# Row maxima of a cross-attention in three bf16 parts, gated scores in other banks, and new orders: a one-core decoder layer

## The chip, the core and the metric

The program runs on one core of a Trainium2 chip. The metric is device time in microseconds (us). The kernel before has a median of 259.57 us over 3 runs (258.29 to 259.60). A difference of about 0.5% either way is what a measurement of this kernel can tell from no change.

The core's engines each work through a list of instructions in order and meet at semaphores: TensorE (PE; its weight loads are PEld), VectorE (DVE), ScalarE (ACT), GpSimd (POOL), and the queue that issues most transfers (SP).

## What is computed

One decoder layer on 16 sequences of 128 positions and 128 channels, in float32. Three parts, each added to the residual x:

```
x = x + gated_linear_attention(layernorm(x))        # 4 heads, chunks of 64, decay gates, rms norm, silu gate
x = x + cross_attention(layernorm(x), ctx)          # 16 heads of depth 8, 120 keys for each sequence
x = x + x + experts(layer_norm(x))                  # top 1 of 8 experts, 256 slots each, gelu (the experts keep their residual)
```

The change touches mostly the second part. For a sequence it computes

```
scores = (q @ wq.T + bq) (ctx @ wk.T + bk).T / sqrt(8)     # by head, 128 queries x 120 keys
attn   = softmax(scores)                                    # the row maximum is taken off ahead of exp
out    = attn (ctx @ wv.T + bv)
```

In the first part, the gated scores are the products of gated queries and keys within a chunk of 64, masked to be causal.

## The kernel before

The 16 sequences go in 8 groups of 2. All groups run through the same chain of steps, and several groups are under way at once. What each engine does next is written out by hand in five tables, `ORDER_PE`, `ORDER_ACT`, `ORDER_DVE`, `ORDER_POOL` and `ORDER_SP` (L42 to L91). A token such as `s0:3` is step `s0` of group 3, and `play` (L111) issues the steps of a table one by one, with the waits that each step holds. So an instruction whose wait isn't over holds up all that stands behind it on its engine. When all groups are done, the tokens go to a table in memory (`slots`), and the eight experts read them back from it.

The steps of a group on PE, in the order of the data: `xt` (transposes of the normed x), `z`, `v`, `gg`, `qk` (projections), `sc` (gated scores), `o`, `ms` (mean of squares by a product), `wo`; then for the cross-attention `kv` (keys and values), `xt2`, `q`, the scores below, `pv`, `pt`, `ot`, `xo`; then `zt`, `lg`, `rk` for the router.

The scores are kept in four PSUM banks, `W` (`bank_w`), and they are made twice. For sequence b of a group:

1. `s0` or `s1` (L584): for each of four tiles of 4 heads one product of 32 rows, queries on partitions, 4 x 120 scores in a bank.
2. `r0` to `r3` on DVE (L1031): the negated row maxima, two reductions for a sequence, into `max_neg`.
3. `t0` or `t1` (L607): the scores again, transposed, keys on partitions, 16 products of 32 rows into the same banks.
4. `m0` or `m1` (L595): a float32 transpose of `max_neg` into bank `K`; `mo0` or `mo1` on DVE (L1039): it is spread out into `max_own` so that each of 4 heads has a part of its own.
5. `ta0` or `ta1` (L618): four products of a matrix of ones with `max_own`, 512 columns each in float32, that add the negated maxima onto the transposed scores.
6. `e0`, `e1` (or `e2`, `e3`) on ACT (L870): exp of the banks into `prob`, two instructions for a sequence.

All four banks are taken by one name, "W": `take` waits until what used it last is over. `s1` of a group can start only when `e1` is done, and `s0` of the next group only when `e3` is done.

The gated scores `sc`, the output `o` and the mean of squares `ms` use banks `G0` and `G1`, as the projections of all groups do. Keys and values of a group (`kv`) use bank `K`.

Products of a matrix of ones, `warm`, stand between the steps as filler: 39 by `fa` (L706, into bank 3 of `W`), 84 by `fd` (L711, into `G0`), and 20 ahead of the experts (L750). They compute nothing that is used.

Each POOL step that scatters rows (`sc` in `ORDER_POOL`, L401) and each expert's return (L434) first runs a tiny multiplication, `carry` (L398), that the next one waits for. The scatter of group 0 also waits until all of `slots` has been filled with defaults by eight transfers of the SP queue (`init`, L286).

## Time and profile before

| | us |
|---|---|
| median of 3 runs | 259.57 |
| the profiled execution | 258.9 |
| its span, first to last instruction | 257.1 |
| PE busy | 229.0 |
| DVE busy | 153.6 |
| ACT busy | 137.0 |
| POOL busy | 108.1 |

The span is what the trace shows; the profiled execution's own time is 1.8 us longer. Busy time of PE holds the filler too. A row of a timeline or of a table by line names the source line, the engine, what is written and read, the shapes, and in brackets what ended the idle time before it.

### The profile page before, as it was taken

Reading aid. Unit: us, or ns where it says so; the run is one execution under the profiler, and the core shown is the slowest. Engines: PE = TensorE matmul, PEld = TensorE weight load, DVE = VectorE, ACT = ScalarE, POOL = GpSimd, SP = SyncE. Lnnn points to the kernel's source line nnn. Section 1 sums busy time; section 2 is a strip of 40 time slices with the busy share of each in tenths; the row PEclk is TensorE's granted clock in tenths of the full one; section 3 lists DMA queues with packets and bytes.
Section 4 is the critical chain, followed back from the end, with each engine's and each line's share of the span. In section 5 each row is a group of like instructions: output and inputs, shape, how many; then the busy total and the mean of one; then the engine's idle time right before and its main releaser. Section 6 shows DMA issues by size and latency. Waiting matters only on the chain.

```text
span 257.1 us, 6159 instructions
## 1 busy us (share of the span) xinstructions
PE 229.0 (89%) x2351; PEld 154.5 (60%) x2361; DVE 153.6 (60%) x424; ACT 137.0 (53%) x299; POOL 108.1 (42%) x152
## 2 busy tenths in 40 slices
PE   1989999999999899997998978999999986999980
PEld 0457656657666566764674846555655442799970
DVE  2357887778787978963896977854682430022130
ACT  2467756868774575765668674545326120744410
POOL 0164171214302445618322619484163563045654
PEclk9999999999999999999999999999999999999996
DMA  6970000000000630593000001101020122930100
GB/s 223 313 251 23 19 1 3 0 3 3 19 3 3 188 121 4 146 237 111 21 3 4 3 0 41 46 21 41 3 67 3 47 78 74 231 79 29 33 16 32
DMA packets 14476, 16.31 MB, mean 63 GB/s; under 512 B 1585, under 2 KB 11187, under 8 KB 14448
## 3 DMA queue, kind: packets, MB, share of 16 engines
q1 hardware_dynamic: 13168, 13.05, 17.6%
q0 software_dynamic: 1280, 2.87, 3.2%
q8 instruction: 19, 0.31, 0.5%
q14 instruction: 9, 0.07, 0.1%
HBM read 9.88 MB, written 6.32 MB: 63 GB/s over the span
## 4 chain that ended last, share of the span: by engine, by line
PE 67%; issue 11%; POOL 5%; DMA 5%; DVE 4%; ACT 4%; SPq 2%; POOLq 0%; DVEq 0%
PE bank_g L711 7%; PE bank_w L732 5%; PE bank_w L584 5%; PE bank_w L607 5%; PE bank_w L618 5%; PE bank_m L637 4%; DMA ctx_g<-in_ctx_t 3%; PE bank_k L743 3%; PE bank_k L541 3%; PE bank_g L530 2%; PE bank_g L519 2%; PE bank_w L706 2%; PE bank_g L503 2%; ACT prob L870 2%; PE bank_m L743 2%
## 5 line engine op out<-in xcount | busy, mean ns | idle before, releaser
L870 ACT ACTIVATE prob<-bank_w 120x1024 f32<-120x1024 f32 x32 | 31.3, 1020 | 21.0 <-PE bank_w L618 21.0
L1031 DVE TENSOR_REDUCE max_neg<-bank_w 128x8 f32<-128x960 f32 x32 | 35.5, 1150 | 5.4 <-PE bank_w L584 5.3
L344 POOL TENSOR_TENSOR og_t<-o_work 128x512 f32<-128x512 f32 x8 | 10.2, 1277 | 31.4 <-ACT o_work L841 31.4
L338 POOL TENSOR_TENSOR silu<-g_sb,g_sig 128x512 f32<-128x512 f32 x8 | 10.3, 1286 | 24.7 <-ACT g_sig L823 24.7
L711 PE MATMUL bank_g<-warm 128*128 128x512 bf16 x77 | 19.7, 379 | 0.6 <-issue 0.3
L411 POOL DMA_INDIRECT slots<-rows,to_slot x16 | 16.4, 1025 | 5.6 <-issue 5.1
L607 PE MATMUL bank_w<-q_nat,k_own 32*120 32x128 f32 x512 | 18.4, 280 | 0.0
L584 PE MATMUL bank_w<-k_own,q_nat 32*128 32x480 f32 x128 | 17.4, 613 | 0.7 <-ACT prob L870 0.4
L618 PE MATMUL bank_w<-max_own,ones 32*120 32x512 f32 x128 | 17.4, 612 | 0.3 <-DVE max_own L1039 0.3
L607 PEld LDWEIGHTS bank_w<-q_nat,k_own 32*120 32x120 f32 x512 | 15.3, 177 | 2.5 <-issue 1.3
L637 PEld LDWEIGHTS bank_m<-prob,v_aug 120*18 120x18 f32 x512 | 13.0, 98 | 5.9 <-issue 5.6
L637 PE MATMUL bank_m<-prob,v_aug 120*18 120x128 f32 x512 | 16.3, 274 | 0.2 <-issue 0.2
L374 POOL TENSOR_SCALAR y<-x,mv,rs 128x128 f32<-128x128 f32 x16 | 13.3, 836 | 6.8 <-ACT rs L793 6.5
L399 POOL TENSOR_TENSOR pool_pause<-mh 128x1 f32<-128x1 f32 x16 | 3.1, 195 | 30.9 <-DVE silu L1130 13.1
L332 POOL TENSOR_TENSOR z_sp<-z_rel,z_ln 128x256 f32<-128x256 f32 x8 | 5.9, 735 | 24.1 <-ACT z_ln L806 24.1
L361 POOL TENSOR_TENSOR k_own<-k_nat,shapes 128x960 f32<-128x960 f32 x8 | 14.8, 1850 | 2.0 <-ACT k_nat L846 2.0
L732 PE MATMUL bank_w<-tok_t,wi_e 128*128 128x256 f32 x64 | 15.2, 381 | 0.1
L1039 DVE TENSOR_TENSOR max_own<-bank_k,shapes 128x512 f32<-128x512 f32 x16 | 11.0, 688 | 6.0 <-PE bank_k L595 5.8
L900 ACT ACTIVATE tok_t<-bank_g,early 128x256 f32<-128x256 f32 x8 | 4.5, 564 | 15.8 <-PE bank_g L725 15.7
L732 PEld LDWEIGHTS bank_w<-tok_t,wi_e 128*128 128x128 f32 x64 | 11.5, 190 | 1.5 <-ACT tok_t L900 0.3
L907 ACT ACTIVATE hid<-bank_w 128x512 f32<-128x512 f32 x16 | 9.5, 597 | 5.3 <-PE bank_w L732 5.2
L711 PEld LDWEIGHTS bank_g<-warm 128*128 128x128 bf16 x84 | 7.9, 100 | 7.2 <-issue 1.1
(148 smaller groups left out, 527.3 us busy)
## 6 DMA issues: line engine op xcount, KB each, us to landing
slots<-empty SPq DMA_DIRECT2D x8, 258.0 KB, 7.0
wi_e<-in_wi SPq DMA_DIRECT2D x8, 256.0 KB, 6.4
wo_e<-in_wo SPq DMA_DIRECT2D x8, 256.0 KB, 6.5
o_work<-slots SPq DMA_DIRECT2D x8, 130.0 KB, 3.4
out<-rows SPq DMA_DIRECT2D x8, 128.0 KB, 2.0
att<-slots SPq DMA_DIRECT2D x8, 128.0 KB, 2.7
ctx_g<-in_ctx_t SPq DMA_DIRECT2D x8, 120.0 KB, 2.7
x_all<-in_x SPq DMA_DIRECT2D x1, 768.0 KB, 8.8
```

Source lines behind the costliest of these rows:

```text
L361: pool.tensor_tensor(k_own[par][:, :, :, :], k_nat[par][:, :, :].unsqueeze(2).to_broadcast([P, GROUP, PER, KEYS]), S("own_head").unsqueeze ...
L374: op = pool.tensor_scalar(y[:, b, :], x2[par][:, b, :], mv3[:, s, 0:1], rs3[:, s, 0:1], ALU.subtract, ALU.mult)
L411: pool.indirect_dma_start(out=slots, out_offset=bass.IndirectOffsetOnAxis(ap=to_slot[par][:, b:b + 1], axis=0), in_=rows[par][:, b, :], in ...
L584: mm = pe.matmul(W[:, i, 0:PER * KEYS], q_nat[par][rows_i, b * L:(b + 1) * L], k_own[par][rows_i, b, :, :].rearrange("p h k -> p (h k)"), ...
L607: pe.matmul(W[0:KEYS, i, j * L:(j + 1) * L], k_own[par][rows_i, b, j, :], q_nat[par][rows_i, b * L:(b + 1) * L], start=(j == 0), stop=False)
L618: mm = pe.matmul(W[0:KEYS, i, :], ones[rows_i, :], max_own[b][rows_i, :, :].rearrange("p h t -> p (h t)"), start=False, stop=True)
L637: mm = pe.matmul(M[TILE * i:TILE * i + PAIR, (2 * b + u) * L:(2 * b + u + 1) * L], v_aug[g % 3][:, b, h, :], prob[b][:, h, :], start=(j == ...
L711: pe.matmul(G0[:, :], warm[:, 0:P], warm[:, :], start=True, stop=True)
L732: mm = pe.matmul(W[:, 2 * (e % 2) + i // 2, (i % 2) * CAPACITY:(i % 2 + 1) * CAPACITY], wi_e[:, e, i * P:(i + 1) * P], tok_t[e % 2][:, :], ...
L743: mm = pe.matmul((K, M)[e % 2][:, c * D:(c + 1) * D], hid[e % 2][:, i, c * P:(c + 1) * P], wo_e[:, e, i, :], start=(i == 0), stop=(i == HT ...
L870: act.activation(prob[b][:, 8 * u:8 * u + 8, :].rearrange("p h t -> p (h t)"), W[0:KEYS, 2 * u:2 * u + 2, :].rearrange("p a t -> p (a t)") ...
L1031: dve.tensor_reduce(max_neg[b][:, 2 * u:2 * u + 2, 0:PER], W[:, 2 * u:2 * u + 2, 0:PER * KEYS].rearrange("p a (h k) -> p a h k", h=PER), A ...
```

## The change

Six things change at once.

**Maxima in three parts.** The negated maxima of both sequences of a group are cut into three bf16 parts that add up to them, by four small DVE instructions (`hs`). Two bf16 products with an identity (`m`, one step for a group in place of `m0` and `m1`) turn them into bank `K`, one DVE copy (`mo`) makes a bf16 tile `max_t16`, and `ta0`, `ta1` add them with 16 bf16 products of 128 columns for a sequence, each with a selector matrix `pick` that takes the rows of one head's three parts. `s1` now stands ahead of `t0` in all groups: both sequences' maxima are taken first, then come both transposed halves.

**Banks.** `sc`, `o` and `ms` of groups 0 and 1 go to banks 0 and 1 of `W`, and `kv` of groups 1 and 2 to bank 3 of `W`. The four banks now have a name each, and the score steps wait for all four.

**Loads.** The first load of constants holds 391 of its 1159 columns; the other 768 follow as a load of their own behind x of group 1. The rest of x comes in two loads.

**GpSimd.** The `carry` multiplications and their waits are gone.

**Filler.** 16 products ahead of the steady part in place of 39, 69 in place of 84 at the end of the groups; they now wait for their bank as other steps do. The 20 ahead of the experts stay.

**Orders.** All five tables are written anew.

The diff, cut to its core (the tables by one line each):

```
-    fa:0 fa:1 fa:2 fa:3 fa:4 fa:5 fa:6 fa:7 xt:0 fa:8 fa:9 z:0 v:0 fa:10 xt:1 fa:11 fa:12 kv:0 z:1 qk:0 fa:13 fa:14
+    wp:0 fg:0 fg:1 fg:2 fg:3 fg:4 fg:5 xt:0 fh:0 fh:1 z:0 v:0 xt:1 fk:0 fk:1 fk:2 gg:0 qk:0 kv:0 z:1 kv:1 sc:0 v:1
...
-    we:0 init:0 rest:0 ctx:0 we:1 ctx:1 init:1 init:2 ctx:2 init:3 ctx:3 ctx:4 ctx:5 ctx:6 init:4 we:2 we:3 we:4
+    rest:0 ctx:0 sh:0 ctx:1 rest:1 init:0 init:1 ctx:2 init:2 init:3 init:4 init:5 init:6 init:7 ctx:3 we:0 ctx:4
...
+        def take_scores():
+            for signal, count in sorted({free_when[b] for b in SCORE_BANKS if b in free_when}, key=lambda f: f[0].name):
+                nc.tensor.wait_ge(signal, count)
...
+        def late_half(g):
+            return (W[:, 0, :], W[:, 1, :]) if g < EARLY_GROUPS else (G0[:, :], G1[:, :])
...
+        def kv_bank(g):
+            return (W[:, 3, :], "W3") if KV_FIRST <= g < KV_END else (K[:, :], "K")
...
             load_x(0, 0, GROUP)
-            sp.dma_start(early[:, :], early_d).then_inc(N["early_in"], 16)
+            sp.dma_start(early[:, 0:FIRST_W], early_d[:, 0:FIRST_W]).then_inc(N["early_in"], 16)
+            load_x(1, GROUP, 2 * GROUP)
+            sp.dma_start(early[:, FIRST_W:EARLY_W], early_d[:, FIRST_W:EARLY_W]).then_inc(N["proj_in"], 16)
...
             def sc(g):
                 par = g % 2
-                after(pool, N["carried"], g)
                 if g == 0:
                     pool.wait_ge(slots_set, 16 * EXPERTS)
...
-                carry()
...
+            def setp(i):
+                pool.wait_ge(N["shapes_in"], 16)
+                pool.tensor_copy(pick[:, :, :], S("own_row").unsqueeze(2).to_broadcast([P, PER, KEYS])
+                                 ).then_inc(N["pick_set"], 1)
...
+            def max_tile(b, i, j, to):
+                rows_i = slice(TILE * i, TILE * (i + 1))
+                return pe.matmul(to[0:KEYS, j * L:(j + 1) * L], pick[rows_i, j, :],
+                                 max_t16[rows_i, b * L:(b + 1) * L], start=False, stop=(j == PER - 1))
...
+            def m(g):
+                if g == 0:
+                    pe.wait_ge(N["shapes16_set"], 1)
+                pe.wait_ge(N["parts_set"], g + 1)
+                take("K")
+                for b in range(GROUP):
+                    mm = pe.matmul(K[:, b * L:(b + 1) * L], max16[:, b, :, :].rearrange("p i r -> p (i r)"),
+                                   S16("ident"), start=True, stop=True)
+                mm.then_inc(N["mt_done"], 1)
+                until("K", N["mo_set"], g + 1)
...
-                    for i in range(TILES):
-                        rows_i = slice(TILE * i, TILE * (i + 1))
-                        mm = pe.matmul(W[0:KEYS, i, :], ones[rows_i, :],
-                                       max_own[b][rows_i, :, :].rearrange("p h t -> p (h t)"),
-                                       start=False, stop=True)
+                    if b == 0:
+                        pe.wait_ge(N["mo_set"], g + 1)
+                    for j in range(PER):
+                        for i in range(TILES):
+                            mm = max_tile(b, i, j, W[:, i, :])
...
+            def hs(g):
+                def part(k):
+                    return max16[:, :, :, k * PER:(k + 1) * PER]
...
+                dve.wait_ge(N["max_set"], 4 * g + 4)
+                after(dve, N["mt_done"], g)
+                dve.tensor_copy(part(0), max_neg[:, :, :, :]).then_inc(N["split_step"], 1)
+                dve.wait_ge(N["split_step"], 3 * g + 1)
+                dve.tensor_tensor(max_rest[:, :, :, :], max_neg[:, :, :, :], part(0), ALU.subtract
+                                  ).then_inc(N["split_step"], 1)
+                dve.wait_ge(N["split_step"], 3 * g + 2)
+                dve.tensor_copy(part(1), max_rest[:, :, :, :]).then_inc(N["split_step"], 1)
+                dve.wait_ge(N["split_step"], 3 * g + 3)
+                dve.tensor_tensor(part(2), max_rest[:, :, :, :], part(1), ALU.subtract).then_inc(N["parts_set"], 1)
+
+            def mo(g):
+                dve.wait_ge(N["mt_done"], g + 1)
+                after(dve, N["t_done"], 2 * g)
+                dve.tensor_copy(max_t16[:, :], K[:, 0:T]).then_inc(N["mo_set"], 1)
```

Three places show how the orders move. The first is PE from the first scores of group 0 (`s0:0`) on. Before:

```order
L584 MATMUL bank_w<-k_own,q_nat 128x480 x4
L530 MATMUL bank_g<-o_work,shapes 128x512
L481 MATMUL bank_g<-xn_t,early 128x256 x2
L489 MATMUL bank_g<-xn_t,early 128x256
L490 MATMUL bank_g<-xn_t,early 128x256
L595 MATMUL bank_k<-early,max_neg 128x128
L607 MATMUL bank_w<-q_nat,k_own 120x128 x16
L455 MATMUL bank_g<-early,xn 128x128 x2
L618 MATMUL bank_w<-max_own,ones 120x512 x4
L541 MATMUL bank_k<-wo_g,og_t 128x128 x4
L503 MATMUL bank_g<-q_blk,kk 128x128 x8
L584 MATMUL bank_w<-k_own,q_nat 128x480 x4
```

The same place now, where L611 is the scores, L616 the transposed scores, L642 the turn of the maxima and L621 the product that adds them:

```order
L611 MATMUL bank_w<-k_own,q_nat 128x480 x4
L480 MATMUL bank_g<-early,xn 128x128 x2
L520 MATMUL bank_g<-xn_t,early 128x256
L521 MATMUL bank_g<-xn_t,early 128x256
L489 MATMUL bank_g<-xn_t,w 128x256
L611 MATMUL bank_w<-k_own,q_nat 128x480 x4
L535 MATMUL bank_g<-q_blk,kk 128x128 x8
L574 MATMUL bank_k<-wo_g,og_t 128x128 x4
L616 MATMUL bank_w<-q_nat,k_own 120x128 x16
L642 MATMUL bank_k<-shapes,max 128x128 x2
L621 MATMUL bank_w<-max_t,pick 120x128 x16
```

The second scores (second row of L584 or L611) stood behind the first sequence's last product and now stand ahead of both transposed halves; `ms:1` (L530) and `gg:2` (L481), which stood behind `s0:0`, are issued earlier than this piece now.

The second place is DVE at the maxima of group 0. Before, from `r0:0` on:

```order
L1031 TENSOR_REDUCE max_neg<-bank_w 128x2x4 x2
L999 TENSOR_SCALAR g_sb<-bank_g 128x512
L1039 TENSOR_TENSOR max_own<-bank_k,shapes 128x512
L973 TENSOR_TENSOR kk<-bank_g,e_neg 128x2x2x64
L977 SCALAR_TENSOR_TENSOR q_blk<-bank_g,shapes,e_pos 128x4x64 x2
```

Now, from `r2:0` on (L1074 is the reduction, L1086 to L1093 the four steps of the split, L1098 the copy):

```order
L1074 TENSOR_REDUCE max_neg<-bank_w 128x8 x2
L1086 CAST max<-max_neg 128x8x4
L1088 TENSOR_TENSOR max_rest<-max_neg,max 128x32
L1091 CAST max<-max_rest 128x8x4
L1093 TENSOR_TENSOR max<-max_rest,max 128x8x4
L1054 TENSOR_TENSOR x<-bank_k,x_all 128x256
L973 BN_STATS st<-x 128x6 x2
L975 MEMSET pause 128x1
L977 BN_AGGR mv<-st 128x2 x2
L1098 CAST max_t<-bank_k 128x256
```

Between the split and the copy stands `x1` of group 1 (L1054 with its statistics). In groups 0, 1, 2 and 6 an `x1` stands at this place, in the other groups other steps or none.

The third place is the SP queue where `slots` gets its defaults. Before, the last four of the eight transfers (L288) stand around the first output (L299, `st:0`):

```order
L294 DMA ctx_g<-in_ctx_t 128x240 x4
L288 DMA slots<-empty 128x2x258
L302 DMA wi_e<-in_wi 128x512
L303 DMA wo_e<-in_wo 128x512
L302 DMA wi_e<-in_wi 128x512
L303 DMA wo_e<-in_wo 128x512
L302 DMA wi_e<-in_wi 128x512
L303 DMA wo_e<-in_wo 128x512
L299 DMA out<-rows 128x2x128
L288 DMA slots<-empty 128x2x258 x2
L294 DMA ctx_g<-in_ctx_t 128x240
L288 DMA slots<-empty 128x2x258
```

Now all eight (L314) stand behind the loads of x, around the third load of the context (L320):

```order
L320 DMA ctx_g<-in_ctx_t 128x240
L297 DMA x_all<-in_x 128x1024
L314 DMA slots<-empty 128x2x258 x2
L320 DMA ctx_g<-in_ctx_t 128x240
L314 DMA slots<-empty 128x2x258 x6
L320 DMA ctx_g<-in_ctx_t 128x240
L328 DMA wi_e<-in_wi 128x512
L329 DMA wo_e<-in_wo 128x512
```

No transfer of defaults waits behind an output any more.

## Rows read from the trace of the kernel before

**Rows 1.** The page: span, and busy time of each engine with its share.

```profile
span 257.1 us, 6159 instructions
PE 229.0 (89%) x2351; PEld 154.5 (60%) x2361; DVE 153.6 (60%) x424; ACT 137.0 (53%) x299; POOL 108.1 (42%) x152
```

**Rows 2.** The line of the score products: ns, first and last start.

```profile
L584 PE MATMUL bank_w<-k_own,q_nat x128: 561/598/665, 37.3 to 188.6; 32*128 32x480 f32 x128
```

**Rows 3.** Stretches: length, busy PE, PEld, DVE, ACT, POOL; clock, DMA, GB/s.

```profile
37.30:188.60 151.30, 142.25 (x1754) 93.49 (x1757) 114.17 (x280) 95.23 (x205) 63.30 (x80) 1.00 0.16 45
115.00:120.00 5.00, 3.12 (x70) 2.17 (x68) 0.84 (x2) 2.54 (x8) 4.54 (x6) 1.00 0.45 163
188.60:211.60 23.00, 21.53 (x204) 11.54 (x199) 11.07 (x43) 6.30 (x15) 11.89 (x22) 1.00 0.14 44
```

**Rows 4.** Stretches, filler of L711 alone: length, busy PE, PEld; clock, DMA.

```profile
37.30:188.60 151.30, 7.19 (x28) 2.90 (x32) 1.00 0.16 45
```

**Rows 5.** Timeline, one score loop of a sequence: start, us, engine, line, idle before.

```profile
55.84 1.09 PE L584 MATMUL bank_w<-k_own,q_nat 32*128 32x480 f32 x8
...
56.98 2.23 DVE L1031 TENSOR_REDUCE max_neg<-bank_w 128x8 f32<-128x960 f32 x2 [0.88 <-PE bank_w L584]
...
59.64 1.15 PE L607 MATMUL bank_w<-q_nat,k_own 32*120 32x128 f32 x32
...
59.74 0.69 DVE L1039 TENSOR_TENSOR max_own<-bank_k,shapes 128x512 f32<-128x512 f32 x1 [0.53 <-PE bank_k L595]
...
60.61 1.04 PE L618 MATMUL bank_w<-max_own,ones 32*120 32x512 f32 x8
...
61.71 1.94 ACT L870 ACTIVATE prob<-bank_w 120x1024 f32<-120x1024 f32 x2 [1.06 <-PE bank_w L618]
```

**Rows 6.** By line: count, busy us, mean ns, idle before.

```profile
L618 PE MATMUL bank_w<-max_own,ones 32*120 32x512 f32 x128 | 17.4, 612 | 0.3 <-DVE max_own L1039 0.3
...
L1039 DVE TENSOR_TENSOR max_own<-bank_k,shapes 128x512 f32<-128x512 f32 x16 | 11.0, 688 | 6.0 <-PE bank_k L595 5.8
...
L595 PE MATMUL bank_k<-early,max_neg 128*128 128x128 f32 x16 | 4.9, 304 | 2.6 <-DVE max_neg L1031 2.6
```

**Rows 7.** Timeline at the last ranks: bf16 products, then small DVE steps.

```profile
211.03 0.17 PE L698 MATMUL bank_m<-hot,shapes 128*128 128x8 bf16 x1
211.03 0.10 PEld L699 LDWEIGHTS bank_m<-tiles_before,shapes 128*128 128x128 bf16 x1
211.06 0.17 PE L699 MATMUL bank_m<-tiles_before,shapes 128*128 128x8 bf16 x1
211.26 0.17 DVE L1113 TENSOR_TENSOR r_own<-bank_m,hot 128x16 f32<-128x16 f32 x1
211.47 0.17 DVE L1118 TENSOR_REDUCE to_slot<-r_own 128x2 uint32<-128x16 f32 x1
```

**Rows 8.** Timeline of SP, POOL and PE around the first scatter.

```profile
105.16 1.01 SPq L288 DMA_DIRECT2D slots<-empty  x2
114.14 0.19 POOL L399 TENSOR_TENSOR pool_pause<-mh 128x1 f32<-128x1 f32 x1 [6.91 <-DMA slots<-empty]
119.69 0.67 PE L464 MATMUL bank_g<-xn_t,w 128*128 128x256 f32 x2 [1.88 <-DVE o_work L1005]
```

**Rows 9.** Timeline of the first ten us, on DVE and PE.

```profile
3.38 0.49 DVE L927 BATCH_NORM_STATS2 st<-x_all 128x6 f32<-128x128 f32 x2 [1.72 <-DMA x_all<-in_x]
5.48 0.79 PE L713 MATMUL bank_w<-early 16*128 16x128 f32 x2 [5.48 <-DMA early<-in_early]
6.20 3.59 PE L706 MATMUL bank_w<-warm 128*128 128x512 bf16 x8
9.59 0.61 PE L455 MATMUL bank_g<-early,xn 128*128 128x128 f32 x2
```

**Rows 10.** Timeline of POOL at the last scatter.

```profile
211.81 0.20 POOL L399 TENSOR_TENSOR pool_pause<-mh 128x1 f32<-128x1 f32 x1 [1.55 <-DVE to_slot L1118]
212.53 1.10 POOL L411 DMA_INDIRECT slots<-rows,to_slot  x1 [0.52 <-issue]
```

275 lines of the change are left out of this document (139 added, 136 removed).

## The prediction

> **What bounds the kernel now.** I read the page first, then stretches, the line of the score products, one score loop in the timeline, and the places where a wait ends late. The page [rows 1] says that PE is busy for 229.0 of 257.1 us, and the next engine, DVE, for 153.6. The line of the scores [rows 2] gives the pace: sixteen sets of them, two for a group, lie between 37.3 and 188.6, with about 0.6 us of the last set's own length at the end, so 150.7 us for 15 steps, 20.1 us a group. In that stretch [rows 3] PE is busy for 142.3 of 151.3 us (94%), of which 7.2 are filler [rows 4]; so 135.1 us are real work, 9.0 are idle. DVE is busy for 114.2 (75%), ACT for 95.2.
>
> A second thing could set the pace: the four score banks. One loop of a sequence [rows 5] runs from the scores at 55.84 to the end of the exp at 61.71 + 1.94 = 63.65, so 7.8 us, and two make 15.6 us a group. That is 4.5 us under the pace: the loop alone doesn't bound the middle; PE's queue does, by making each step of the loop wait its turn. The end [rows 3] is another matter: from 188.6 to 211.6 PE is filled up, and the last group's chain sets the time. Behind 211.6 come the experts, whose products don't change.
>
> **The change part by part.** The sums are against the profiled execution (span 257.1, 1.8 more around it, 258.9 in all; the median shown, 259.6, is 0.7 above).
>
> *Adding the maxima.* L618 takes 17.4 us for 16 sequences [rows 6], so 1.09 each: four tiles of 512 columns side by side. Now there are 16 bf16 products of 128 columns. The trace has no such product. Nearest row: the transposed scores are 16 products of the same tile shape in float32, 32 records in 1.15 us [rows 5], 0.036 a record; bf16 is one record each, so 16 x 0.036 = 0.58. From below, small bf16 products with their loads follow each other at 0.03 (211.03 to 211.06, [rows 7]), 0.48 in all; from above, loads of 0.10 in single file give 1.6. I take 0.55, by the row of the same shape: 16 x 0.54 = 8.6 us of PE less (9.8 to -8.2).
>
> One rule speaks against that. The row first: t's records stand 0.036 apart [rows 5]. The Trainium skill ("TensorE: Matmul & The Clock Gate", section "Wait — 56ns, not 53.3ns?") says that without hardware decode each matmul costs about 62 ns of the sequencer whatever its size; by it 16 products would be 0.99 us and the saving only 1.6 us in all. The trace disagrees with it already for 32 products in a row.
>
> *Turning the maxima.* Sixteen float32 transposes, 4.9 us [rows 6], become eight pairs of bf16 products. Between 0.06 (two at 0.03) and 0.61 (no change) a pair; I take 0.25, a load of 0.10 and a last product of 0.17 [rows 7]: 8 x 0.25 = 2.0, saving 2.9 us. On PE then 11.5 us less, of which 15/16, 10.8 us, are in the stretch from 37.3 to 188.6.
>
> How much of it comes through? PE was busy 94% there, so most; but DVE (75% now, 114/140 = 81% then) and the loop stand close behind, and every in-order queue loses something. I take seven tenths, **7.5 us** (bounds 0 and 12).
>
> *DVE.* Out go 16 spreadings, 11.0 us [rows 6]. In come 8 copies of half the width, at half to all of 0.69, say 0.4 each, 3.2 us; and 32 small dependent steps, 0.21 from one start to the next (211.26 to 211.47, [rows 7]), 6.7 us. Sum 9.9, about 1 us less: nothing on the path.
>
> *The loop in the banks.* Now scores and maxima twice first: 2 x (1.14 to the first reduction + 2.23) = 6.74; split 4 x 0.21 = 0.84; turn 0.53 as now (reductions end at 59.21, the spreading starts at 59.74); copy 0.4; to the product 0.18; product 0.55 and 0.06 to exp; exp 1.94; t1 0.05 + 1.15, product 0.55, 0.06, exp 1.94 [rows 5, 7]. Together 15.0 against 15.6: **-0.6 us** in the last group, where it is the path (bounds -3 and +2.5, as the orders put router steps of earlier groups between the two reductions and between the two exps, and in front of the last `pv`). In the other groups it is under the pace. What is new is a wait on both sequences: `ta0` can't start before `r3` and `mo`, and behind `mo` stand `mk` and `xn2` on DVE.
>
> *Filler.* 123 products become 85. They stand where PE waits anyway, so their absence alone gains nothing, and costs nothing as long as the granted clock stays where it is (1.00 in all stretches of [rows 3]). Only in front of the first transpose do they delay work, next.
>
> *Start.* The first reduction on x starts at 3.38, and early constants let PE start at 5.48 [rows 9]; these are 391 columns instead of 1159 now. x took the queue up to 3.38 and the constants the 2.1 us behind it; a third of them is 0.7, so PE starts at 4.1, 1.4 earlier. Behind that, eight fillers take 3.59 us, 0.449 each, and the transpose stands at 9.59. Six take 2.69, 0.9 less. **-2.3 us** (-3 to -0.5: `v`, `gg`, `qk` now wait for a second load, which is behind x of group 1 only). The reductions and norm of the first x don't wait behind the small product on ACT any more; that isn't the last to come, as fillers still cover it. The scores of groups 0 and 1 in other banks free `G0` and `G1` for projections earlier; `s0:0` then waits for banks 0, 1 and 3 of the score banks, from which `lm:1` and `gr:1` read last, both ahead of `s0:0`'s own input `q:0` on ACT or early on DVE. I cost it at nothing (-2 to +1).
>
> *Defaults of the slots.* POOL waits 6.91 us up to 114.14 for the last transfers of defaults, which SP issued only at 105.16, behind the first output [rows 8]. Behind POOL's wait stands the gate of group 5; so PE sits idle until 119.69, and it is busy only 3.12 of the 5 us from 115 [rows 3]. Now all eight transfers are issued early. **-1.9 us**, PE's idle time (0 to -6.9: POOL's whole wait).
>
> *`carry`.* At the last scatter [rows 10] the small multiplication takes 0.20, and 0.52 more pass until the transfer starts. There is one such place at the last scatter and one at the last return. I take 0.2 for each, **-0.4 us** (0 to -1.4).
>
> Sum: -7.5 - 0.6 - 2.3 - 1.9 - 0.4 = -12.7. Span 244.4, time **246.2 us**.
>
> **The rivals.**
>
> *A: PE's relief doesn't come through.* DVE and the score loop take the bound over. For it: in the busiest stretches several in-order queues wait for each other. Against: DVE has 25% idle. With two tenths of 10.8 passed, 2.2, the sum is -7.4, 251.5 us; without the slots' 1.9 it is 253.4.
>
> *B: more comes through.* All 10.8 us, and 4 for POOL's stall, 2 for the end: -10.8 - 2.6 - 2.3 - 4 - 0.4 = -20.1, so 238.8. For it: PE is 94% busy. Against: 9.0 us of idle time that stay somewhere.
>
> *C: the small products don't run at the pace of t.* If loads of 0.10 go in single file, 1.6 instead of 1.09, PE gains 8.2 on `ta` and loses 2.9: +5.3, of which 15/16 count fully, +5.0; with -0.6 - 2.3 - 1.9 - 0.4 this is -0.2, 258.7: the change would give nothing. At 0.99, by the page's price, the relief is 4.5, and the time some 251. Against: the rows of t.
>
> *D: slower, by the paired maxima.* `ta0` of a group waits for both sequences' maxima and for `mo`, and in groups 0, 1, 2 and 6 `x1` of the next group stands between split and `mo` on DVE. `x1` waits for `wo`, `wo` for POOL. If that is late by w, PE stands at `ta0` with its whole queue behind it, the banks are held, and exp of both sequences comes late. Seven group steps then cost 7w: from w = 12.7/7 = 1.8 us it eats up the gain, at 2.5 us the time is 246.2 + 17.5 = 263.7. For it: the loop had 4.5 us of slack a group, and now both sequences hang on one chain. Against: `wo` stands ahead of `m` on PE too, and DVE has time.
>
> *E: nothing of the stall was on the path, and the new orders put their own waits in:* within 0.5%, as C.
>
> **How the numbers follow.** The forecast, 241.5 to 250.5, has 0.60; A 0.14; B 0.12; C and E together 0.07; D 0.07. About 0.5%, 1.3 us, is what a measurement of this kernel can tell from no change. Faster by more: the forecast, A and B, 0.86. Within: C and E, 0.07. Slower: D, 0.07. The range goes from 238.0, which takes in most of B, to 254.5, which takes in A; left out are C, D, E and the rim of B, some 0.18.
>
> **What would show it.** In the profile after: `ta` at 0.5 to 0.6 us a sequence and PE's busy time some 11 us less for `m` and `ta`, besides the filler; 18.5 to 19 us between the scores of neighbouring groups; the first transpose at 7.3; no wait of POOL on the defaults; the small steps of the split at 0.2 apiece. The forecast is wrong if `ta` takes a microsecond, if DVE is the engine that PE waits for at each `ta0`, if the granted clock falls in the middle, or if the pace of the scores stays at 20.

## The result, and the profile after

The changed kernel takes **240.94 us** in the median (239.87 to 244.63), the kernel before, on the same chip, 261.02 (258.29 to 264.76). The ratio is 0.9256 (95% interval 0.9215 to 0.9297): 7.4% faster. Ratios here and below leave out executions more than 1.5% above the fastest of their kernel, which is why this one isn't just 240.94/261.02. The forecast was 246.2 with a range of 238.0 to 254.5, so the time lies in the range, but below the 241.5 at which the forecast itself ended and near rival B. The profiled execution took 242.51 us, its span is 240.5.

The page of the kernel after, first rows (busy time, share of the span, instructions), for [rows 1]:

```profile
span 240.5 us, 6341 instructions
PE 213.5 (89%) x2442; PEld 156.2 (65%) x2451; DVE 149.5 (62%) x447; ACT 136.3 (57%) x299; POOL 105.0 (44%) x136
```

The score products of the kernel after (ns, first and last start), for [rows 2]:

```profile
L611 PE MATMUL bank_w<-k_own,q_nat x128: 561/598/665, 31.5 to 168.3; 32*128 32x480 f32 x128
```

Its two stretches, from the first scores to the end of the last, and on to the last ranks, for [rows 3]:

```profile
31.50:168.90 137.40, 126.86 (x1740) 91.63 (x1744) 113.01 (x303) 90.84 (x200) 63.25 (x75) 0.96 0.11 33
168.90:191.80 22.90, 21.36 (x308) 13.47 (x312) 10.32 (x40) 8.42 (x17) 10.85 (x19) 1.00 0.14 46
```

The filler alone in the first of them, for [rows 4]:

```profile
31.50:168.90 137.40, 4.44 (x16) 1.79 (x19) 0.96 0.11 33
```

The first scores start 5.8 us earlier (31.5, before 37.3). Each group's `s0` is read off the same line: 31.5, 52.0, 69.9, 90.1, 110.6, 129.3, 147.6 and 164.4, so 19.0 us a group; before 37.3 to 179.2, 20.3. Between first and last `s0` 9.0 us went. From the last `s0` to the last slot index it takes 29.5 us (before 32.4), 2.9 less; from there to the end of the span 46.6 (before 45.5), 1.1 more. Together -5.8 - 9.0 - 2.9 + 1.1 = -16.6, the difference of the spans. The prediction had -2.3, -9.4, -0.6 and -0.4 in these places. So the middle met the forecast in its sum, in part by luck (see below), and the start and the tail gave more.

The rows by line of the new maxima (busy us, mean ns, idle before), for [rows 6]:

```profile
L621 PE MATMUL bank_w<-max_t,pick 32*120 32x128 bf16 x256 | 6.5, 216 | 0.8 <-DVE max_t L1098 0.8
L642 PE MATMUL bank_k<-shapes,max 128*128 128x128 bf16 x16 | 2.2, 218 | 2.3 <-DVE x L1054 1.9 <-ACT v_aug L897 0.3
...
L1086 DVE CAST max<-max_neg 128x32 bf16<-128x32 f32 x8 | 2.7, 333 | 0.3
L1088 DVE TENSOR_TENSOR max_rest<-max_neg,max 128x32 f32<-128x32 f32 x8 | 3.1, 384 | 0.3
L1091 DVE CAST max<-max_rest 128x32 bf16<-128x32 f32 x8 | 1.5, 186 | 0.3
L1093 DVE TENSOR_TENSOR max<-max_rest,max 128x32 bf16<-128x32 f32 x8 | 1.5, 192 | 0.3
L1098 DVE CAST max_t<-bank_k 128x256 bf16<-128x256 f32 x8 | 3.3, 411 | 1.9 <-PE bank_k L642 1.9
```

On PE 17.4 + 4.9 became 6.5 + 2.2: 13.6 us less, where 11.5 were expected. On DVE 11.0 became 12.1, where 9.9 were expected. Two of the four split steps are too long, 333 and 384 ns where their like take 186 and 192. The timeline shows which. Split and turn of group 0, with what POOL does beside it, and the first and second product rows that run at half pace (start, us, engine, line, idle before):

```profile
37.16 1.77 PE L535 MATMUL bank_g<-q_blk,kk 64*128 64x128 f32 x16 [0.59 <-ACT z_rel L846]
...
38.58 1.26 POOL L364 TENSOR_TENSOR silu<-g_sb,g_sig 128x512 f32<-128x512 f32 x1
38.87 1.78 PEld L574 LDWEIGHTS bank_k<-wo_g,og_t 128*128 128x128 f32 x8 [0.22 <-issue]
38.87 2.07 PE L574 MATMUL bank_k<-wo_g,og_t 128*128 128x128 f32 x8
38.98 0.90 DVE L1086 CAST max<-max_neg 128x32 bf16<-128x32 f32 x1
39.80 1.79 POOL L387 TENSOR_TENSOR k_own<-k_nat,shapes 128x960 f32<-128x960 f32 x1
39.92 1.72 DVE L1088 TENSOR_TENSOR max_rest<-max_neg,max 128x32 f32<-128x32 f32 x1
...
41.67 0.18 DVE L1091 CAST max<-max_rest 128x32 bf16<-128x32 f32 x1
41.89 0.19 DVE L1093 TENSOR_TENSOR max<-max_rest,max 128x32 bf16<-128x32 f32 x1
...
42.56 0.27 PE L642 MATMUL bank_k<-shapes,max 128*128 128x128 bf16 x2 [0.53 <-DVE x L1054]
```

Add start and length. The first step ends at 39.88, 0.04 us behind POOL's gate product (38.58 + 1.26 = 39.84); the second at 41.64, 0.05 behind POOL's keys (39.80 + 1.79 = 41.59). Behind POOL the steps take 0.18 and 0.19. So this split takes 3.1 us; that of group 1 takes 1.4, and the other six 0.82 to 0.89. The turn names `x1` (L1054) as what it waited for last: `wo` has left its result in bank `K`, which the turn needs, and `x1`, which empties it, stands behind the split on DVE. So the split holds the turn twice, by its operand and by its bank.

The granted clock was 1.00 in all of [rows 3]. In the kernel after it falls (stretches, columns as in [rows 3]):

```profile
35.00:40.00 5.00, 3.92 (x29) 2.96 (x30) 4.86 (x9) 2.72 (x8) 2.11 (x3) 0.75 0.02 3
40.00:45.00 5.00, 3.47 (x57) 2.74 (x57) 4.86 (x14) 1.33 (x3) 1.59 (x1) 0.84 0.00 0
45.00:50.00 5.00, 5.00 (x69) 4.03 (x70) 3.27 (x15) 2.00 (x4) 0.00 (x0) 0.72 0.00 0
...
95.00:100.00 5.00, 4.59 (x85) 4.04 (x85) 4.02 (x7) 0.00 (x0) 4.83 (x7) 0.66 0.01 3
...
200.00:205.00 5.00, 3.91 (x11) 2.87 (x12) 0.17 (x1) 3.01 (x4) 0.00 (x0) 0.66 0.91 231
```

0.75 or 0.66 of 5 us is a mean of stretches at the upper of the two levels, 2.4 GHz, and at the lower, 1.2: the set of 16 products at 37.16 takes 1.77 us, which takes 1.16 at full clock. Ahead of it PE had waited 1.22 us for the first reductions and 0.59 for ACT. Runs 7, 8 and 12 have the same two waits there and keep 1.00 from 35 to 40, so these waits alone don't decide it. The fall at 200 lies in the first expert's hidden products, where the end got its 1.1 us longer; run 7, which has no fall there, takes 45.1 us from the last slot index to the end of the span, against 46.6.

### The profile page after: what moved, and what is told of

Same layout as the page of the kernel before. It is cut to its first block, busy times and chain, and to the rows that moved or that the text cites. A ratio compares the mean times of both kernels' runs of the same rounds, so it can differ in the third digit from the quotient of the medians.

```text
span 240.5 us, 6341 instructions
## 1 busy us (share of the span) xinstructions
PE 213.5 (89%) x2442; PEld 156.2 (65%) x2451; DVE 149.5 (62%) x447; ACT 136.3 (57%) x299; POOL 105.0 (44%) x136
## 4 chain that ended last, share of the span: by engine, by line
PE 63%; DVE 17%; issue 7%; ACT 6%; DMA 3%; POOL 2%; POOLq 1%; SPq 0%; DVEq 0%; ACTq 0%
PE bank_w L774 6%; PE bank_g L749 6%; PE bank_m L680 5%; PE bank_w L616 5%; DVE max_neg L1074 5%; PE bank_w L611 3%; PE bank_m L785 3%; PE bank_k L785 3%; PE bank_g L499 3%; PE bank_g L510 2%; PE bank_g L535 2%; ACT prob L916 2%; PE bank_g L552 2%; PE bank_m L707 2%; PE bank_k L574 2%
## 5 line engine op out<-in xcount | busy, mean ns | idle before, releaser
L1074 DVE TENSOR_REDUCE max_neg<-bank_w 128x8 f32<-128x960 f32 x32 | 35.6, 1148 | 5.0 <-PE bank_w L611 5.0
L611 PE MATMUL bank_w<-k_own,q_nat 32*128 32x480 f32 x128 | 17.4, 612 | 3.0 <-DVE max_neg L1074 2.0
L616 PE MATMUL bank_w<-q_nat,k_own 32*120 32x128 f32 x512 | 18.4, 280 | 0.0
L616 PEld LDWEIGHTS bank_w<-q_nat,k_own 32*120 32x120 f32 x512 | 15.3, 178 | 2.7 <-ACT prob L916 1.1
L774 PE MATMUL bank_w<-tok_t,wi_e 128*128 128x256 f32 x64 | 16.6, 405 | 0.0
L680 PEld LDWEIGHTS bank_m<-prob,v_aug 120*18 120x18 f32 x512 | 13.7, 101 | 4.1 <-issue 3.7
L463 POOL DMA_INDIRECT out<-silu,place x8 | 7.8, 971 | 19.1 <-DVE silu L1186 17.9
L923 ACT ACTIVATE pv<-bank_m 128x512 f32<-128x512 f32 x8 | 4.8, 598 | 16.0 <-PE bank_m L680 16.0
L774 PEld LDWEIGHTS bank_w<-tok_t,wi_e 128*128 128x128 f32 x64 | 12.5, 205 | 1.9 <-ACT tok_t L946 0.3
L819 ACT ACTIVATE ve<-mv,eps_t 128x2 f32<-128x2 f32 x16 | 4.6, 288 | 13.0 <-DVE mv L977 13.0
```

What stands on the lines that cost most here:

```text
L611: return pe.matmul(to[:, 0:PER * KEYS], q_nat[g % 2][rows_i, b * L:(b + 1) * L], k_own[g % 2][rows_i, b, :, :].rearrange("p h k -> p (h k) ...
L616: pe.matmul(to[0:KEYS, j * L:(j + 1) * L], k_own[g % 2][rows_i, b, j, :], q_nat[g % 2][rows_i, b * L:(b + 1) * L], start=(j == 0), stop=False)
L680: mm = pe.matmul(M[TILE * i:TILE * i + PAIR, (2 * b + u) * L:(2 * b + u + 1) * L], v_aug[g % 3][:, b, h, :], prob[b][:, h, :], start=(j == ...
L774: mm = pe.matmul(W[:, 2 * (e % 2) + i // 2, (i % 2) * CAPACITY:(i % 2 + 1) * CAPACITY], wi_e[:, e, i * P:(i + 1) * P], tok_t[e % 2][:, :], ...
L1074: dve.tensor_reduce(max_neg[:, b, 2 * u:2 * u + 2, :], W[:, 2 * u:2 * u + 2, 0:PER * KEYS].rearrange("p a (h k) -> p a h k", h=PER), AX.X, ...
```

## The experiments

All ratios are to the kernel before, which ran beside each.

**1. The defaults of the slots alone, in the kernel before.**

```
-    we:0 init:0 ... init:3 ctx:3 ctx:4 ctx:5 ctx:6 init:4 we:2 we:3 we:4
-    st:0 init:5 init:6 ctx:7 init:7 we:5 ...
+    we:0 init:0 ... init:3 init:4 init:5 init:6 init:7 ctx:3 ctx:4 ctx:5 ctx:6 we:2 we:3 we:4
+    st:0 ctx:7 we:5 ...
```

> The kernel before, with the last four defaults of the slots issued directly behind the fourth on SP's queue, and nothing else moved past a wait. Theory (the term of the prediction): POOL's wait of 6.91 us up to 114.14 goes, and the 1.9 us that PE stood idle from 115 on go with it, so about 1.9 us of 259, a ratio near 0.993. Rival 1: POOL's whole wait was on the path, 6.9 us, ratio near 0.974. Rival 2: the wait is off the path, or the earlier transfers delay context that is needed at once: 0 or a little slower, ratio 1.00. In the trace the wait on the defaults must be gone in all three.

Measured: 260.0 us, ratio 0.999 (0.9935 to 1.0045). POOL's row at the first scatter has no wait in front of it now, for [rows 8]:

```profile
107.24 0.19 POOL L399 TENSOR_TENSOR pool_pause<-mh 128x1 f32<-128x1 f32 x1
```

And `s0` of group 4, which started at 120.3, starts at 118.4; up to group 3 the starts agree within 0.1. That is the 1.9 us of the prediction, in the place where it put them, and it is kept up to the last scores (186.7, before 188.6). The time doesn't show it: the profiled spans differ by 0.8 us, and the interval takes in a ratio of 1, while the 0.993 of the theory lies just outside.

**2. Earlier context alone, and 3. context with a part of the new start order, in the kernel before.**

```
-    we:0 init:0 rest:0 ctx:0 we:1 ctx:1 init:1
+    rest:0 ctx:0 ctx:1 we:0 init:0 we:1 init:1            (run 2)
-    xt:1 fa:11 fa:12 kv:0 z:1 qk:0 fa:13                  (PE)
+    xt:1 fa:11 fa:12 qk:0 kv:0 z:1 fa:13                  (run 3: this too)
-    n1:1 xn:1 setm:0 n1:2 scan:0 xn:2 qk:0 gc:0           (DVE)
+    n1:1 xn:1 setm:0 scan:0 qk:0 n1:2 xn:2 gc:0
-    v:0 p1:2 dec:0 za:1                                   (ACT)
+    v:0 dec:0 p1:2 za:1
```

> The kernel before, with the remaining constants and the context of groups 0 and 1 issued ahead of the first expert weights and the first default of the slots on SP's queue; the size of the first load stays. Theory (found in the trace after): the 3.6 us by which the first scores came nearer to the first transpose, unforeseen, are context and x that landed late, so that kv:0, standing ahead of qk:0 on PE, and the norm of the second x on DVE held everything behind them; with earlier context alone the first scores come 1.5 to 3.5 us earlier than 37.3, and the time falls by as much, ratio 0.986 to 0.994. Rival: the 3.6 us are the new orders of PE and DVE (qk:0 ahead of kv:0): first scores at 37 as before, ratio 1.00.

> The kernel before with the earlier context of an earlier run (first scores at 35.8 there, 37.3 before) and, beside it, the first projections of q and k ahead of the keys and values of the context on PE, the first scan and q and k on DVE ahead of the norm of the third x, and the exponentials of the decay ahead of that norm's root on ACT. Theory: the 3.6 us of the start that the prediction didn't foresee are 1.5 us of context and the rest is this order: first scores at 33.5 to 34.7. Rival: the rest lies elsewhere (banks, the order behind the first scores of the gated attention): first scores at 35 or later. The time itself follows by at most as much, which other disturbances of this kernel, some 1%, can cover.

Measured: run 2 has 260.1 us, ratio 0.9984 (0.9947 to 1.0021), the first scores at 35.8. Run 3 has 261.04, ratio 1.0058 (1.0016 to 1.0100), the first scores at 37.8. So context is worth 1.5 us at the first scores, which the time of run 2 doesn't show, and the piece of the order that I thought worth the rest costs 2.0. The row that says why, from the timeline of PE in run 3:

```profile
18.42 0.89 PE L481 MATMUL bank_g<-xn_t,early 128*128 128x256 f32 x3 [1.34 <-ACT z_rel L801]
```

`gg` of group 0 stands behind `z` of group 1, whose result lies in the projections' banks until ACT has read it. ACT does that 1.4 us later than before (17.82, before 16.39), since the root of the third norm stands ahead of it and waits for `n1:2`, which the edit put later on DVE. In the kernel after the keys of groups 1 and 2 and the gated scores of groups 0 and 1 lie in the score banks. The theory of run 3 falls in this form: this piece of the new order, without the new banks, is worse than the old. The new banks weren't tried in the old order.

**4. The bf16 maxima alone, in the old orders and banks.**

```
+            def split(g, b):                    # directly behind the second reduction, 16 times
+                dve.tensor_copy(part(0), max_neg[b][:, :, :])
+                dve.tensor_tensor(max_rest[b][:, :, :], max_neg[b][:, :, :], part(0), ALU.subtract)
+                dve.tensor_copy(part(1), max_rest[b][:, :, :])
+                dve.tensor_tensor(part(2), max_rest[b][:, :, :], part(1), ALU.subtract)
-                    pe.transpose(K[:, 0:L], max_neg[b] ..., ident)
+                    pe.matmul(K[:, 0:L], max16[b] ..., S16("ident"))
-                    for i in range(TILES):      # ones with max_own, 512 columns
+                    for j in range(PER):        # pick with max_t16, 128 columns, 16 products
```

> The kernel before in its own orders and banks, with the maxima in three bf16 parts, each sequence by itself: split directly behind the second reduction (4 small steps, 16 times), one bf16 product for the turn, a copy of 128 columns, 16 selector products of 128 columns. Theory (the largest term of the prediction): PE's work falls by some 13 us (ta 1.09 to about 0.4, the turn 0.30 to 0.14), seven tenths or more come through: 7 to 10 us faster, ratio 0.96 to 0.973. Rival A: in the old orders DVE and the score loop take the bound over, and the new orders are what let the relief through: 0 to 2.5 us, ratio 0.99 to 1.00. Rival D: the four small steps stand in single file ahead of each turn and cost more than they give: above 1.00.

Measured: 271.77 us, ratio 1.0439 (1.0358 to 1.0519), **4.4% slower**. The rival of slower steps was right, and the theory, the prediction's largest term, fell for the old orders. By line, in this kernel: the turn of the maxima on PE with the idle time before it, and the four split steps.

```profile
L604 PE MATMUL bank_k<-shapes,max 128*128 128x128 bf16 x16 | 3.7, 231 | 17.5 <-DVE max L1059 11.7 <-DVE x L1017 4.4 <-issue 1.3
...
L1052 DVE CAST max<-max_neg 128x16 bf16<-128x16 f32 x16 | 4.8, 301 | 0.6
L1054 DVE TENSOR_TENSOR max_rest<-max_neg,max 128x16 f32<-128x16 f32 x16 | 7.3, 455 | 0.5
L1057 DVE CAST max<-max_rest 128x16 bf16<-128x16 f32 x16 | 5.4, 339 | 0.6
L1059 DVE TENSOR_TENSOR max<-max_rest,max 128x16 bf16<-128x16 f32 x16 | 4.4, 272 | 0.6
```

PE stands 17.5 us idle ahead of the turns, before 2.6 [rows 6]. The split steps are busy 21.9 us; alone one takes 0.17, so 64 take 10.9, and 11.0 are something else. A timeline of one split that shows it, with POOL's rows and the turn:

```profile
103.13 0.18 DVE L1052 CAST max<-max_neg 128x16 bf16<-128x16 f32 x1
103.14 0.75 POOL L335 TENSOR_TENSOR z_sp<-z_rel,z_ln 128x256 f32<-128x256 f32 x1 [5.19 <-ACT z_ln L815]
103.34 0.58 DVE L1054 TENSOR_TENSOR max_rest<-max_neg,max 128x16 f32<-128x16 f32 x1
...
103.85 1.78 POOL L364 TENSOR_TENSOR k_own<-k_nat,shapes 128x960 f32<-128x960 f32 x1
103.95 1.71 DVE L1057 CAST max<-max_rest 128x16 bf16<-128x16 f32 x1
...
105.70 0.20 DVE L1059 TENSOR_TENSOR max<-max_rest,max 128x16 bf16<-128x16 f32 x1
...
105.95 0.23 PE L604 MATMUL bank_k<-shapes,max 128*128 128x128 bf16 x1 [2.40 <-DVE max L1059]
```

The first cast starts ahead of POOL's sum and takes 0.18. The subtraction then waits out that sum (103.92, POOL 103.89), the second cast POOL's keys (105.66 and 105.63), and PE waits with them.

**5. The same without the split.** The reductions write one bf16 part; all keys of a row are shifted by the same rounded maximum.

```
-                    dve.tensor_reduce(max_neg[b][:, 2 * u:2 * u + 2, :], ...)
-                    if u == 1:
-                        split(g, b)
+                    dve.tensor_reduce(max16[b][:, 2 * u:2 * u + 2, 0:PER], ...)
```

> The old orders and banks with bf16 maxima once more, but the split is left out: the two reductions of a sequence write bf16 maxima at once, in one part instead of three (each row's scores are shifted by one rounded maximum, the same for all its keys). Turn, copy of 128 columns and selector products stay. Theory: what made the bf16 maxima 4.4% slower in the old orders is the split, four dependent steps (0.84 us, up to 3.6 where POOL's products run beside them) that stand directly between the second reduction and the turn, 16 times; without it the relief of PE comes through: 7 to 12 us faster than the kernel before, ratio 0.955 to 0.975. Rival 1: it is the products or the lower granted clock (0.95 in the mean) that make the old orders slow, not the split: ratio 1.03 to 1.045. Rival 2: the old orders take no relief, because other waits take over: ratio 0.99 to 1.01.

Measured: 252.77 us, ratio 0.9741 (0.9666 to 0.9816). That fits the theory, though the interval reaches past its 0.975, and neither rival. By the ratios 18.1 us lie between this run and the one before it, and the turn on PE has its old wait again:

```profile
L602 PE MATMUL bank_k<-shapes,max 128*128 128x128 bf16 x16 | 3.6, 224 | 2.6 <-DVE max L1038 2.6
```

So the products give 2.6% in the old orders, about 6.7 us, and the split takes that back and 11.4 more. It costs 18.1/16 = 1.1 us for each sequence. Not all of that is waiting. PE has the same 2489 product records in both runs, busy for 229.3 us in run 4 and 220.9 here, at mean granted clocks of 0.953 and 0.976: 8.4 us of busy time go with the lower clock, which came and went with the split. How much of the 18.1 us is the clock, how much the four steps themselves and how much POOL beside them, no run in the old orders shows.

**6. All parts but orders, banks, `carry` and filler.** The kernel of run 4, with the smaller first load and SP's issues as in the kernel after (but the rest of x in one load).

```
+            sp.dma_start(early[:, 0:FIRST_W], early_d[:, 0:FIRST_W])
+            load_x(1, GROUP, 2 * GROUP)
+            sp.dma_start(early[:, FIRST_W:EARLY_W], early_d[:, FIRST_W:EARLY_W])
+    rest:0 ctx:0 sh:0 ctx:1 init:0 init:1 ctx:2 init:2 ... init:7 ctx:3 we:0 ctx:4
```

> As the run before (maxima in three bf16 parts in the old PE, DVE, ACT and POOL orders and banks), and beside it the smaller first load, SP's issues in the order of the changed kernel. Theory: the parts are nearly additive: 7 to 10 for the maxima, 2.3 for the first load, 1.5 to 3.5 for context, 1.9 for the defaults: 12 to 16 us, ratio 0.94 to 0.955; what is left to the changed kernel (0.926) are the new orders, the banks, carry and filler, 4 to 8 us. Rival: the parts aren't additive, since the relieved PE waits at the same places whichever of them is taken: within 2 us of the better single one, ratio 0.96 or more, and nearly all of the gain needs the new orders.

Measured: 271.37 us over four executions (267.88 to 272.39) against 260.84; no ratio is on record, but all four lie above the longest of the kernel before (263.16). The scores start 1.6 us earlier than in run 4 (35.9 against 37.5) and end 1.6 earlier, and the profiled spans differ by 1.6. So with the split in the way 1.6 us came through of the 5.7 or more that the theory had for the loads and the defaults. The rival was right that the parts aren't additive, but not in its number: it had no case for slower.

**7 to 10. From the kernel after: unchanged, float32 maxima, one first load, more filler.**

```
8:  -  dve.tensor_copy(part(0), ...) and the three steps behind it
    +  max_own spread out twice a group; four float32 products of 512 columns a sequence; orders and banks as after
9:  -  early[:, 0:FIRST_W] first, the rest of it behind the second x
    +  sp.dma_start(early[:, :], early_d)
10: -  EXPERT_FILLER = 20          +  EXPERT_FILLER = 30
    -  z:3 s1:0 sc:2               +  z:3 fk:0 fk:0 fk:0 fk:0 fk:0 fk:0 s1:0 fk:0 fk:0 fk:0 sc:2
```

> The changed kernel once more, unaltered, as the measure for the three that run beside it: ratio to the kernel before near 0.926 by every theory, with the granted clock below 1.0 between 37 and 50, 95 and 100, and 200 and 205 us if these dips belong to the kernel and not to one execution.

Measured: 240.5 us, ratio 0.9255 (0.9198 to 0.9312). The clock falls again between 40 and 50, to 0.69 and 0.62 of the two stretches, this time behind a wait of 2.06 us at the turn of group 0:

```profile
41.90 0.37 PE L642 MATMUL bank_k<-shapes,max 128*128 128x128 bf16 x2 [2.06 <-DVE x L1054]
```
```profile
40.00:45.00 5.00, 2.35 (x21) 1.84 (x22) 4.83 (x16) 1.75 (x4) 0.94 (x1) 0.69 0.00 0
```

Between 95 and 100 and between 200 and 205 it is 1.00 here. So the first dip came in both executions (and in runs 9 to 11), and the other two come and go: the kernels of runs 10 and 11 have one near 95, those of runs 9, 11 and 12 one near 200.

> The changed kernel in its own orders, banks and loads, with the maxima back in float32: two float32 transposes a group, two spreadings on DVE in place of four split steps and a copy, and one float32 selector product of 512 columns for each tile. Theory: PE gets 13 us of work back, of which seven tenths or more count: 7 to 11 us slower than the changed kernel, ratio to the kernel before 0.955 to 0.97. Rival: the orders and the banks made the gain, and the maxima were beside other work: under 2 us slower, ratio 0.926 to 0.934.

Measured: 249.97 us, ratio 0.9616 (0.9557 to 0.9675). 3.6% between the two, 9.4 us of 260: the theory. The profiled execution with float32 maxima kept the clock at 1.00 from 35 to 50, so the 9.4 us are what is left of the relief after run 7's fall there. In the new orders the bf16 maxima are worth what the prediction said (7.5 and 0.6) and a little more. Orders, banks, loads, defaults and `carry` together give 3.8%, 10.0 us, where the prediction had 2.3 + 1.9 + 0.4 = 4.6.

> The changed kernel with the early constants in one load again, ahead of the second x. Theory (a term of the prediction, 1.4 of its 2.3 us; the other 0.9 are two fillers, which stay out here): the first product starts 1.4 us later, near 5.5, the first scores at about 33, and the time is 1.4 us longer, ratio to the changed kernel 1.006. Rival 1: the projections wait for other things anyway, 0. Rival 2: the later x of group 0's neighbour is held back too, up to 2.3 us.

Measured: 244.0 us, ratio 0.9389 (0.9331 to 0.9447); first product at 5.56, first scores at 32.7 (30.9 in run 7). The ratio to run 7 is 1.0145, 3.5 us, and with both intervals 1.4 to 5.6: the smaller load is worth its 1.4 us at least. The first scores show 1.8 of it, and the two profiled executions, at mean clocks of 0.977 and 0.976, lie 2.35 us apart (242.06 and 239.71). The other four of run 9 have 0.962 to 0.964; whether the lower clock belongs to the load is open.

> The changed kernel with filler products where PE stood idle before the granted clock fell: 30 in place of 20 ahead of the experts, six ahead of the second scores of group 0 and three behind them. Theory: the clock stays at 1.0 between 37 and 50 and between 200 and 205, products there take half as long, and 2 to 4 us are gained, ratio to the changed kernel 0.983 to 0.992. Rival 1: PE wasn't the bound in those stretches, so the clock costs nothing: 1.00. Rival 2: the filler delays the products behind it by more than the clock gives back: 1 to 3 us slower.

Measured: 239.53 us, ratio 0.9185 (0.9106 to 0.9265), which can't be told from run 7. In the profiled execution, the longest of its four, the clock stayed at 1.00 from 195 to 205, but was 0.91 and 0.75 from 40 to 50: PE was busy for 2.03 of 5 us there, since the idle time lies behind the filler, at the turn that waits for the split. The run leaves open what the clock costs.

**11. The kernel after without the split.** Edit as in run 5.

> The changed kernel without its split: the reductions write bf16 maxima at once, in one part. Theory: in the new orders the split is hidden but for group 0, where it takes 2.9 us instead of 0.84 and PE idles 2.1 us for it, and in part for group 1; 2 to 4 us are gained, ratio to the changed kernel 0.983 to 0.992 (about 0.912 to 0.918 to the kernel before), DVE's busy time 8 us less. Rival 1: nothing but group 0 waits and its 2 us are taken back by the next wait: 1.00. Rival 2: every group's split stands on the path (0.84 x 8): 7 us or more, ratio 0.97 or less.

Measured: 237.42 us, ratio 0.9127 (0.9076 to 0.9178), 1.4% under the kernel after (0.9127/0.9256), 3.4 us: what the theory gave. Over eight splits of pairs that is 0.4 us each, against 1.1 for each sequence in the old orders. Where it was gained this run's profile doesn't show, as its clock fell from 35 to 45 too (0.85 and 0.81) and its turn of group 0 stands at 42.73; run 12 does.

**12. The kernel after, with POOL made to wait for the split.**

```
                 pool.wait_ge(N["gsig_set"], g + 1)
+                if g == 2:
+                    pool.wait_ge(N["parts_set"], 1)
 ...
                 pool.wait_ge(N["x1_set"], g + 1)
+                if g == 1:
+                    pool.wait_ge(N["parts_set"], 2)
```

> The changed kernel with two waits added on POOL: the gate's product that ran from 37.9 and, behind it, the keys of group 1 begin when the split of group 0 is done, and a sum of the residual of group 1 when the split of group 1 is done. Theory: DVE's small steps are held by POOL's products (two of them ended within 0.05 us of the end of POOL's product), so both splits take 0.8 to 0.9 us instead of 2.9 and 1.4; the turn of group 0 starts 2 us earlier, and 0 to 2 us are left of that at the end, ratio to the changed kernel 0.992 to 1.00. Rival: the steps are slow for a reason of their own (their width, the first run of the code): they stay at 2.9 in group 0 and the time is the same or longer by POOL's delay of 1.3 us.

Measured: **236.19 us**, ratio 0.9105 (0.9045 to 0.9165): 1.6% under the kernel after, 3.9 us, the lowest median of these kernels, though not to be told from run 11, by two waits added. Split and turn of group 0 again:

```profile
38.24 0.18 DVE L1090 CAST max<-max_neg 128x32 bf16<-128x32 f32 x1
38.45 0.19 DVE L1092 TENSOR_TENSOR max_rest<-max_neg,max 128x32 f32<-128x32 f32 x1
38.68 0.18 DVE L1095 CAST max<-max_rest 128x32 bf16<-128x32 f32 x1
38.90 0.19 DVE L1097 TENSOR_TENSOR max<-max_rest,max 128x32 bf16<-128x32 f32 x1
...
39.22 1.27 POOL L366 TENSOR_TENSOR silu<-g_sb,g_sig 128x512 f32<-128x512 f32 x1 [1.35 <-issue]
39.68 0.28 PE L646 MATMUL bank_k<-shapes,max 128*128 128x128 bf16 x2
...
40.45 1.79 POOL L391 TENSOR_TENSOR k_own<-k_nat,shapes 128x960 f32<-128x960 f32 x1
```

All eight splits take 0.82 to 0.85 us now; the steps have no slowness of their own. POOL's keys of group 1 run 1.3 us later, at 40.45 instead of 39.15 in run 7, and nobody misses them. The turn starts 2.2 us earlier than in run 7 (39.68, 41.90 there). What I hadn't expected is what follows. The stretches of the kernel with the waits:

```profile
40.00:45.00 5.00, 4.15 (x80) 3.57 (x82) 4.92 (x21) 3.00 (x6) 2.24 (x2) 1.00 0.00 0
45.00:50.00 5.00, 5.00 (x92) 3.04 (x88) 2.07 (x5) 4.73 (x8) 0.00 (x0) 1.00 0.01 3
```

PE is busy for 4.15 us from 40 to 45 (2.35 in run 7), and the clock stays at 1.00 (0.69 and 0.62 there). `s0` of group 1 starts at 47.4 instead of 52.2, 4.8 earlier: 2.2 by the split, and 2.6 between turn and scores, where the products now run at full clock. That is more than the 0 to 2 us expected. 4.9 us are kept up to group 7 (158.1 against 163.0); the profiled spans differ by 3.4, as the clock of this execution falls to 0.66 between 195 and 200, in the first expert, and that of run 7 doesn't.

## Why the prediction came out as it did

The kernels that tell the maxima and the orders apart, as ratios:

| maxima | old orders and banks | new orders and banks |
|---|---|---|
| float32 | 1 | 0.9616 |
| bf16, three parts, split | 1.0439 | 0.9255 |
| bf16, one part, no split | 0.9741 | 0.9127 |
| bf16, three parts, POOL waits | not tried | 0.9105 |

- *PE's relief, 7.5 us:* near in size for the changed kernel (9.4 with the loop's 0.6, run 8), but not as the prediction saw it: as a property of the products, of which seven tenths come through in any order. In the old orders the same maxima cost 11.4 us. The new orders put other work of PE between reductions and turn (`wo` and `t0`, in the rows of group 0 above). The step that failed is "DVE: sum 9.9, nothing on the path": the four steps are on the path wherever the turn stands right behind the reductions. Rival D had the mechanism, PE standing at the maxima with its queue behind it, but looked for the late operand in `wo`; it was the split itself. `x1`, which rival D named ahead of `mo`, holds the turn already: 1.9 of the 2.3 us ahead of L642, in groups 0, 1 and 6.
- *The middle, -9.0 against -9.4:* the sum is right in part by luck. From the first to the last `s0` the traces have 138.7 us with float32 maxima in the new orders (run 8), 132.1 in run 7 and 127.3 in run 12. So the maxima gave 6.6 us there as the kernel stands, and would have given 11.4 without the held split and the clock's fall; the seven tenths stood for neither. The other 3.2 us (141.9 to 138.7) are the defaults' 1.9 and what orders and banks gave.
- *`ta` at 0.55:* 0.40 (6.5 us for 16), below the 0.48 that I gave as the lower end. The records of a set stand 0.025 us apart. The Trainium skill ("TensorE: Matmul & The Clock Gate", section "Wait — 56ns, not 53.3ns?") has about 62 ns of the sequencer for each matmul with hardware decode off; the trace doesn't go by that price here either, for products with a weight load each. Rival C is out.
- *Split steps at 0.2 apiece:* 29 of 32 take 0.15 to 0.22. The other three, in groups 0 and 1, take 0.90, 1.72 and 0.70, and run 12 shows that 1.6% hang on them and on the clock's fall that goes with them. That DVE and POOL can hold each other stood in no term of the sum.
- *The first transpose at 7.3:* 7.35; the first product at 4.12, 4.1 predicted. Then the start went on gaining, 3.5 us more up to the first scores. This is the largest miss. I read the filler only from 37.3 on [rows 4], and never in the start. The start of both kernels, 11 us to the first scores: all work, then the filler alone; the kernel before first, then the kernel after.

```profile
11.00:37.30 26.30, 24.77 (x160) 16.85 (x162) 19.66 (x61) 17.75 (x48) 11.62 (x15) 1.00 0.29 98
11.00:37.30 26.30, 7.09 (x26) 2.76 (x29) 1.00 0.29 98
```
```profile
11.00:31.50 20.50, 20.31 (x141) 15.26 (x142) 15.76 (x54) 17.59 (x48) 10.55 (x13) 1.00 0.90 238
11.00:31.50 20.50, 1.84 (x7) 0.77 (x8) 1.00 0.90 238
```

  PE looks 94% busy before, but 7.1 us of it are filler and 1.5 idle: 8.6 us in which PE waited. After, 2.0 are left, and real work is about the same (17.7 and 18.5). So what the start could gain was there to be read. A first row of that wait stands in the trace of before, PE at the first keys:

```profile
14.46 0.44 PE L553 MATMUL bank_k<-ctx_g,late 128*128 128x240 f32 x1 [1.10 <-DMA ctx_g<-in_ctx_t]
```

  Run 2 gives 1.5 us to it. The other 2 us I put down to the new orders with the new banks and less filler, which I costed at nothing (-2 to +1); no run tests that, and run 3 shows that a part of the order alone doesn't do it. Nor do the parts add up: run 6 has all the loads in the old orders, and its first scores come at 35.9, 1.4 us earlier than before and not 2.9 (1.4 for the first load, 1.5 for context). So most of the 5.8 us needs the new orders, banks or filler.
- *Defaults, 1.9 us:* right in the trace, from `s0` of group 4 to the last scores (run 1); not shown in the time. *`carry`, 0.4:* at the last scatter 0.88 us lie between the index and the transfer, 0.89 before [rows 10]: nothing there.
- *The tail, -0.6:* -2.9, at the edge of the bounds. From the trace alone: 1.7 us lie between the end of the last `pv` and the next `pt` (3.1, now 1.4), as `zt` and `lg` of group 6 now stand ahead of `pv` on PE. No run tests this.
- *The clock stays:* it fell, which the prediction had named as a sign of being wrong. The fall at 200 took the 1.1 us at the end (run 7, without it, is 0.4 under the kernel before there), and the one at group 0, by run 12, up to 2.6 us.

## What to carry to other kernels

Filler time is waiting time: count it with the idle time, in every stretch, before calling an engine full. A chain of tiny dependent steps is cheap only where other work stands between what it reads and what waits for it; so an operation is priced with its place in the order, and a cheaper product can lose by the steps that make its operand. When a small step of DVE is ten times its usual length, look at POOL's row above it: making POOL wait was worth as much as leaving the split out.
